# Low weight parts on VectorE, the front of batch 1 inside the last ranking of batch 0, and queries and keys assembled from the bank

**Profiler page.** The page is one execution under the profiler, slowest core; times in us unless marked ns, Lnnn a source line. Parts: engine busy times, 40 slices in busy tenths (PEclk is TensorE's granted clock), DMA queues, the critical chain, the costliest instruction groups (busy, mean ns, idle before and its releaser), DMA issues.

```text
span 1630.3 us, 21261 instructions
## 1 busy us (share of the span) xinstructions
PE 1382.2 (85%) x7248; PEld 928.8 (57%) x7248; DVE 1217.3 (75%) x2637; ACT 857.8 (53%) x1486; POOL 463.6 (28%) x358
## 2 busy tenths in 40 slices
PE   3458888898988988888889888876599999999997
PEld 2335565564565465465556455444477677776765
DVE  4968878878878978887887886424667967887775
ACT  3224764583583574475475475346255455555553
POOL 4000050050050041032023014005344544554554
PEclk8569999999999999999989999888699999999999
DMA  4000000000000000000000002000000000000000
GB/s 143 10 4 14 8 7 15 1 14 8 8 14 8 8 14 4 11 14 1 15 14 1 14 8 108 14 1 17 1 1 8 7 1 7 7 1 8 7 7 7
DMA packets 14955, 22.77 MB, mean 14 GB/s; under 512 B 7040, under 2 KB 7808, under 8 KB 14208
## 3 DMA queue, kind: packets, MB, share of 16 engines
q1 hardware_dynamic: 14848, 21.43, 4.5%
HBM read 10.66 MB, written 2.10 MB: 8 GB/s over the span
## 4 chain that ended last, share of the span: by engine, by line
PE 42%; DVE 37%; ACT 6%; issue 6%; POOL 4%; DMA 3%; SPq 2%; POOLq 0%; DVEq 0%; ACTq 0%
DVE nm L789 6%; DVE sc_sb L772 5%; DVE m L770 5%; PE S L1192 4%; PE S L1099 4%; PE S L1101 4%; PE S L1100 4%; PE S L1193 3%; DVE sc_sb L758 3%; PE V L1099 3%; PE S L1222 3%; PE S L1223 2%; PE V L1101 2%; PE V L1100 2%; POOL h_lo L385 2%
## 5 line engine op out<-in xcount | busy, mean ns | idle before, releaser
L412 POOL TENSOR_TENSOR h_lo<-hs_sb,h_hi 128x512 fp32r<-128x512 f32 x168 | 219.5, 1307 | 238.4 <-ACT h_hi L622 238.0
L489 ACT ACTIVATE scratch<-S 128x1024 f32<-128x1024 f32 (+3 forms) x256 | 174.6, 702 | 198.0 <-PE S L1223 194.9
L789 DVE TENSOR_REDUCE nm<-S 128x2 f32<-128x256 f32 (+3 forms) x256 | 201.6, 820 | 59.7 <-PE S L1193 58.0
L385 POOL TENSOR_TENSOR h_lo<-scratch,h_hi 128x512 fp32r<-128x512 f32 x128 | 169.1, 1331 | 137.5 <-ACT scratch L532 134.7
L1192 PE MATMUL S<-bad,nbig 128*128 128x384 bf16 (+3 forms) x512 | 162.1, 329 | 54.0 <-DVE nm L789 25.8
L1039 DVE TENSOR_TENSOR gu_sb<-sg_sb,S 128x512 f32<-128x512 f32 x168 | 114.8, 684 | 103.7 <-PE S L1101 65.9
L1193 PE MATMUL S<-k_g,q_m 128*128 128x384 f32 (+3 forms) x512 | 191.0, 458 | 0.0
L1223 PE MATMUL S<-q_m,k_g 128*128 128x256 f32 (+3 forms) x512 | 180.5, 430 | 0.0
L614 ACT ACTIVATE sg_sb<-S 128x512 f32<-128x512 f32 x168 | 100.3, 597 | 120.6 <-PE S L1101 120.3
L377 POOL TENSOR_TENSOR ve<-ms,rms_eps 128x4 f32<-128x4 f32 x8 | 3.6, 444 | 558.7 <-ACT aoT L517 558.7
L1222 PE MATMUL S<-badT,nbig 128*128 128x256 bf16 (+3 forms) x512 | 150.4, 309 | 12.8 <-DVE nm L789 7.9
(11 more groups left out here) (243 smaller groups left out, 3323.6 us busy)
## 6 DMA issues: line engine op xcount, KB each, us to landing
q_m<-q_g SPq DMA_DIRECT2D x128, 64.0 KB, 2.0
x_all<-in_x SPq DMA_DIRECT2D x8, 256.0 KB, 2.6
scratch<-in_w SPq DMA_DIRECT2D x2, 1024.0 KB, 5.9
q_m<-nmT SPq DMA_DIRECT2D x128, 2.0 KB, 1.7
out<-yout SPq DMA_DIRECT2D x8, 256.0 KB, 2.0
stage<-in_gate SPq DMA_DIRECT2D x1, 1344.0 KB, 5.8
stage<-in_up SPq DMA_DIRECT2D x1, 1344.0 KB, 8.6
stage<-in_down SPq DMA_DIRECT2D x1, 1344.0 KB, 11.3
```

What stands on the lines that cost most here:

```text
L385: nc.gpsimd.tensor_tensor(h_lo[:, n % HR, :], h_sb[:, n % HR, :], h_hi[:, n % HR, :].bitcast(F32), ALU.subtract).then_inc(lo_ready.sem, 1)
L412: nc.gpsimd.tensor_tensor(h2_lo[:, r, :], hs_sb[:, r, :], h2_hi[:, r, :].bitcast(F32), ALU.subtract).then_inc(lo2_ready.sem, 1)
L489: nc.scalar.activation(probs[:, e % 4, :, 0:w], S[:, 2 * p:2 * p + 2, 0:w], ACT.Exp, scale=SCALE)\
L789: nc.vector.tensor_reduce(nm[:, g, i, 2 * p:2 * p + 2], S[:, 2 * p:2 * p + 2, 0:n_i], AX.X, ALU.max, negate=True).then_inc(max_done.sem, 1)
```

**Starting point.**

| what | us |
|---|---|
| median of the timed runs | 1624.47 |
| the profiled execution's own time | 1632.19 |
| span of the profiled execution | 1630.3 |
| busy PE / DVE / ACT / POOL | 1382.2 / 1217.3 / 857.8 / 463.6 |
| mean granted TensorE clock | 0.925 |
| `parts` on ScalarE: rounded copy, median (x96) | 0.586 |
| `parts` on ScalarE: scaled and shifted copy, median (x96) | 0.786 |
| `assemble` on VectorE, median (x96) | 0.75 |
| first ranking operation of batch 0 starts at | 42.37 |
| one three-pass projection in the front of batch 1, from 101.07 | 1.53 |

**Task.**

```python
# x: 8 batches x 512 tokens x 128; each sublayer: x = x + layernorm(f(layernorm(x)))
def attention_and_experts(x):                  # first sublayer
    xn = rmsnorm(x, norm1_w)
    q, k, v = heads(xn @ wq), heads(xn @ wk), heads(xn @ wv)   # 16 heads of 8
    qI, kI, wI = xn @ idx_wq, xn @ idx_wk, xn @ idx_ww         # 4 index heads of 64
    idx = einsum('bth,bths->bts', wI, relu(einsum('bthd,bsd->bths', qI, kI)))
    mask = the 64 largest of idx in each row, causal
    x = x + softmax(where(mask, q k^T / sqrt(8), -1e9)) v @ wo
    ff = top-2-of-4 experts, gelu(xn2 @ w1 + b1) @ w2 + b2     # xn2 = rmsnorm(x, norm2_w)
    return x + ff
def experts_2(x):                              # second sublayer
    # 8 experts of width 336, silu(x gate^T) * (x up^T), weighted by router and actor
```

**Change tried.** The low parts of w1 and w2 are made on VectorE instead of GpSimd, between the split of batch 0's transposed input and its index queries; ScalarE casts w2's high part before the parts of batch 0. The front of batch 1 on VectorE stands between rounds of batch 0's last ranking; the transposes of batch 0's mask move into the first maximum stage of body(0). `parts` writes one rounded copy (four buffers instead of two) and `assemble` reads that and the PSUM bank, whose release to TensorE is now signalled by VectorE (`split_done`); every wait on `split_tu` on TensorE becomes a wait on `split_done` with the same count.

```diff
@@ GpSimd
-            for n, (_, cols, hi, lo) in enumerate(SPLIT1[1:], 1):
-                pool.wait_ge(weights_hi.sem, n + 2)
-                nc.gpsimd.tensor_tensor(lo, stage1[:, n % 2, 0:cols], hi.bitcast(F32), ALU.subtract)\
-                    .then_inc(moe_weights_lo.sem, 1)
@@ ScalarE
             weights_high(1)
+            weights_high(2)
             act.wait_ge(filled.sem, 6)
             def parts(b, n):
-                c = C_SPLIT + 3 * (0 if n < HI else 1 if n < HI + G else 2)
-                src = split_bank(n)
+                src, hi = split_bank(n), kq_t[:, n % 4, :].bitcast(F32R)
                 act.wait_ge(split_ps.sem, split_ps.at(b, n + 1))
-                if n >= 2:
-                    act.wait_ge(split_done.sem, split_done.at(b, n - 1))
-                nc.scalar.copy(kq_t[:, n % 2, :].bitcast(F32R), src)
-                nc.scalar.activation(kq_u[:, n % 2, :], src, ACT.Identity, bias=sm1[:, c + 2:c + 3],
-                                     scale=sm1[:, c + 1:c + 2]).then_inc(split_tu.sem, 1)
+                if n >= 4:
+                    act.wait_ge(split_done.sem, split_done.at(b, n - 3))
+                if HI <= n < HI + G:
+                    ins = nc.scalar.activation(hi, src, ACT.Identity, bias=sm1[:, C_SPLIT + 3:C_SPLIT + 4])
+                else:
+                    ins = nc.scalar.copy(hi, src)
+                ins.then_inc(split_hi.sem, 1)
...
             index_keys(0)
-            weights_high(2)
...
-            masks_in(0)
             for n in range(HI):
                 parts(1, n)
             index_keys(1)
+            masks_in(0)
@@ VectorE
             def assemble(b, n):
-                c = C_SPLIT + 3 * (0 if n < HI else 1 if n < HI + G else 2)
+                c = C_SPLIT + (0 if n < HI else 1 if n < HI + G else 2)
                 dst = qi[:, n, :] if n < HI else (k_g if n < HI + G else q_g)[:, (n - HI) % G, :]
-                dve.wait_ge(split_tu.sem, split_tu.at(b, n + 1))
-                nc.vector.scalar_tensor_tensor(dst, kq_t[:, n % 2, :], sm1[:, c:c + 1], kq_u[:, n % 2, :], ALU.mult, ALU.add)\
+                dve.wait_ge(split_hi.sem, split_hi.at(b, n + 1))
+                nc.vector.scalar_tensor_tensor(dst, kq_t[:, n % 4, :], sm1[:, c:c + 1], split_bank(n), ALU.mult, ALU.add)\
                   .then_inc(split_done.sem, 1)
...
-            front(0)
+            norm_split(0)
+            for n, (_, cols, hi, lo) in enumerate(SPLIT1[1:], 1):
+                dve.wait_ge(weights_hi.sem, n + 2)
+                nc.vector.tensor_tensor(lo, stage1[:, n % 2, 0:cols], hi.bitcast(F32), ALU.subtract)\
+                  .then_inc(moe_weights_lo.sem, 1)
+                if n == 1:
+                    index_weights(0)
+            for n in range(HI):
+                assemble(0, n)
+            index_keys(0)
             norm(1)
-            for i in range(NT):
+            for i in range(NT - 1):
                 rank_keys(0, i)
                 pick(0, i)
                 for n in (HI + 2 * i, HI + 2 * i + 1):
                     assemble(0, n)
-            front(1)
+            rank_keys(0, NT - 1)
+            for n in (NSPLIT - 2, NSPLIT - 1):
+                assemble(0, n)
+            norm_split(1)
+            rounds(sc_sb[:, :], 2)
+            index_weights(1)
+            assemble(1, 0)
+            assemble(1, 1)
+            rounds(sc_sb[:, :], 2)
+            assemble(1, 2)
+            assemble(1, 3)
+            index_keys(1)
+            pick(0, NT - 1, 4)
@@ TensorE
             def norm_transpose(b):
                 pe.wait_ge(xn_ready.sem, xn_ready.at(b, 1))
-                if b >= 1:
+                if b == 1:
+                    pe.wait_ge(split_done.sem, split_done.at(0, NSPLIT))
+                elif b >= 2:
                     pe.wait_ge(badT_ready.sem, badT_ready.at(b - 1, NT))
...
                 if n >= 2:
-                    pe.wait_ge(split_tu.sem, split_tu.at(b, n - 1))
+                    pe.wait_ge(split_done.sem, split_done.at(b, n - 1))
                 project(split_bank(n), QI + P * n).then_inc(split_ps.sem, 1)
...
             def mask_transpose(b):
                 pe.wait_ge(bad_ready.sem, bad_ready.at(b, NT))
-                pe.wait_ge(split_tu.sem, split_tu.at(b, NSPLIT))
+                pe.wait_ge(split_done.sem, split_done.at(b, NSPLIT))
+                if b == 0:
+                    pe.wait_ge(split_done.sem, split_done.at(1, HI))
+                    pe.wait_ge(kb_ready.sem, kb_ready.at(1, 1))
...
-                        if g == 0 and (i, p) == (1, 1) and b >= 1:
-                            expert_transpose(b - 1)
+                        if g == 0 and (i, p) == (1, 1):
+                            if b >= 1:
+                                expert_transpose(b - 1)
+                            else:
+                                mask_transpose(0)
...
-            mask_transpose(0)
             x_front(1)
```

More of the change, by code:

```diff
@@ L50 @@
 C_SPLIT = C_B2 + E1
-C_GW = C_SPLIT + 9
+C_GW = C_SPLIT + 4
 N_SMALL1 = C_GW + E1
@@ L117, in build @@
         NSPLIT = HI + 2 * G
-        split_ps, split_tu, split_done = sig("split_ps", NSPLIT), sig("split_tu", NSPLIT), sig("split_done", NSPLIT)
+        split_ps, split_hi, split_done = sig("split_ps", NSPLIT), sig("split_hi", NSPLIT), sig("split_done", NSPLIT)
         NIDX = NT * HI
@@ L170, in build @@
         kb = sb("kb", [P, T], F32R)
-        kq_t = sb("kq_t", [P, 2, T])
+        kq_t = sb("kq_t", [P, 4, T])
         w1_hi = sb("w1_hi", [P, E1 * F1], F32R)
@@ L211, in build @@
         sc_sb = sb("sc_sb", [P, T])
-        kq_u = sb("kq_u", [P, 2, T])
         rec = sb("rec", [P, NT, R])
@@ L1131, in index_project @@
                 if n >= 2:
-                    pe.wait_ge(split_tu.sem, split_tu.at(b, n - 1))
+                    pe.wait_ge(split_done.sem, split_done.at(b, n - 1))
                 project(split_bank(n), QI + P * n).then_inc(split_ps.sem, 1)
             def index_keys(b):
-                pe.wait_ge(split_tu.sem, split_tu.at(b, HI - 1))
+                pe.wait_ge(split_done.sem, split_done.at(b, HI - 1))
                 project(V[:, 1, :], KI).then_inc(ki_ps.sem, 1)
@@ L1141, in index_logits @@
                 if i == 0:
+                    if b == 1:
+                        pe.wait_ge(badT_ready.sem, badT_ready.at(0, NT))
                     pe.wait_ge(split_done.sem, split_done.at(b, HI))
@@ L1155, in key_query @@
                 elif n == HI + G + 1:
-                    pe.wait_ge(split_tu.sem, split_tu.at(b, HI + G))
+                    pe.wait_ge(split_done.sem, split_done.at(b, HI + G))
                 project(split_bank(n), (WK if n < HI + G else WQ) + P * ((n - HI) % G)).then_inc(split_ps.sem, 1)
@@ L1296, in hidden @@
                     elif ahead:
-                        pe.wait_ge(split_tu.sem, split_tu.at(b + 1, HI + 1 + n))
+                        pe.wait_ge(split_done.sem, split_done.at(b + 1, HI + 1 + n))
                     c = slice(P * n, P * n + P)
@@ L1305, in expert_sum @@
                     elif m == 0 and ahead:
-                        pe.wait_ge(split_tu.sem, split_tu.at(b + 1, HI + G + 1 + e))
+                        pe.wait_ge(split_done.sem, split_done.at(b + 1, HI + G + 1 + e))
                     pe.wait_ge(lo_ready.sem, lo_ready.at(b, n + 1))
@@ L1502, in _layouts @@
     one = lambda m: col(np.where(m, 1.0, 0.0).astype(np.float32))
-    sign = lambda hi, lo: col((np.where(hi, 1.0, 0.0) - np.where(lo, 1.0, 0.0)).astype(np.float32))
     k_lo, q_lo, i_lo = part == 1, part == 2, np.arange(P) >= DI
-    split = np.concatenate([sign(~i_lo, i_lo), one(i_lo), one(rows < 0),
-                            sign((part == 0) | (part == 2), k_lo), one(k_lo), one(rows == 3 * DH),
-                            sign(part < 2, q_lo), one(q_lo), one(rows < 0)], 1)
+    ones = rows == 3 * DH
+    split = np.concatenate([-one(i_lo), one(ones) - one(k_lo), -one(q_lo), one(ones)], 1)
     small1 = pad(P, N_SMALL1,
```

**Effect.** The edit saved 1.5% of the run time.

The changed kernel takes 1601.33 us, median of four runs (1598.51 to 1605.84), against 1625.15 us for the kernel before in the same comparison: the ratio is 0.9854, 95% interval 0.9817 to 0.9892, 23.8 us less. The forecast was 1618 us with a range from 1606 to 1629.

What follows compares the result with a forecast made beforehand. VectorE's list order sets the pace up to about 110 us, then expert stages alternate between TensorE, ScalarE and VectorE. Sum: 1624.5 + 4 (start) - 5 + 1 (tail, transposes) - 5.4 - 1 (bodies, relief) = 1618 us, range 1606 to 1629.

Steps and rivals of the forecast that it cites:

- the start: Start, batch 0: w2 subtraction (about 2.3 us) ahead of the index queries delays the ranking to about 46, 4 us later.
- the bodies: Expert stage: shift activation (0.80) leaves each chain bank to query; 0.9 us per batch for six batches, 5.4 us saved.
- The tail of the front: Last mask to first row maximum: 15.8 us become 11, 5 saved; mask transposes in the maximum stage give back almost 1.
- ScalarE's relief elsewhere: Bodies: about 1 us saved in all; most of ScalarE's 8 us per batch is off the path.
- The term that was there: Bodies: 5.4 us from the shift activation leaving the chains, and about 1 for ScalarE's relief elsewhere.
- The term that was put at nothing: Query assembly in the bodies: the forecast's sum has no term for its operand's move from SBUF to the bank.
- The strongest rival named ahead: Seven batches: TensorE waits about 1.2 us each for VectorE-freed banks; start loses 6, ends at 1633; chance of slower 0.12.

**Why the prediction was wrong.**

The forecast was 1618 us; 1601.33 was measured, below the range. The direction was right, and the start came out as forecast; the bodies were forecast at little more than a quarter of their gain, 6.4 us of 23. The expert stretch is here the part of a body from the addition of the attention's output to the last addition of an expert's output.

- The start would lose 4 us to the w2 subtraction standing ahead of the index queries. Right: the subtraction took 2.29 us (2.3 forecast), the ranking began at 46.0 us (46 forecast) instead of 42.4.
- The tail of the front would win 5 us, and start and tail would cancel. The sum was right: the first row maximum came at 108.1 instead of 108.9 us, the attention's output of the first body at 186.8 instead of 186.7. In part that was luck: with the moved work alone the first row maximum came at 105.6 us, and the new assembly took 2.5 us of this back, a price that stood in a rival and in no term of the sum. The moved work alone, without the new assembly, took 1623.05 us, 0.9994 of the kernel before with an interval from 0.9972 to 1.0016.
- The bodies would win 0.9 us each in six bodies, because a query need no longer wait for ScalarE's second activation, plus 1 us altogether for ScalarE's relief elsewhere. This is the step that failed: the expert stretch became 3.3 us shorter in the mean of seven bodies, 23 us in all. The term that was there, 6.4 us, was near: with the second activation back the stretches lose 8.3 us, though 5.5 of them are a collision that the forecast did not have. The term that was put at nothing is the operand that moves from SBUF to the PSUM bank: taken from SBUF again it costs 13 us. The new parts and assembly alone, with the start as before, took 1599.09 us and thus gave the whole gain.

The main cause of the measured outcome is that collisions between VectorE and GpSimd disappear from the expert stretch. In these traces an assembly or an expert addition on VectorE with both tensor operands in SBUF that starts while GpSimd subtracts is held until GpSimd's instruction is over. Before, the last two query assemblies of a body took 3.37 us together for that reason; reading one operand from the PSUM bank they take 1.40 us beside the same three subtractions. GpSimd's small addition behind the attention, held by an assembly, falls from 0.48 to 0.20 us. With nothing changed in the new kernel's instructions but that second operand, taken from SBUF again, both numbers return (3.40 and 0.48 us) and the time is 1611.74 us, 10.4 us of the 23.8. The Trainium skill has the rule: by "SBUF — State Buffer", section "Who interferes with whom", a VectorE instruction with two SBUF inputs contends with a GpSimd instruction that reads SBUF, and one with at most one SBUF input, outside the two-port modes, does not. By that rule, the traces agree, with 1.77 us for a held assembly against 0.74.

The second part is ScalarE's relief, and it too works mostly through a collision. The forecast had its chain right: a shorter way from bank to query lets VectorE come to the third expert's output earlier. What it left out stands in the row behind that output in the trace of before: the addition that follows took 1.59 us beside GpSimd's last subtraction, and takes 0.69 when it comes ahead of it. In six of six bodies before it was held, in none after, and in six of six again when the second activation was put back on ScalarE, which cost 12.8 us in time (1614.16 us) and 1.18 us per body in the trace; the held addition is 0.91 us in each of six bodies. The operand from SBUF cost 1.85 us per body in the trace; 1.85 + 1.18 = 3.0 us of the 3.3 are accounted for by the two runs.

The reason for the miss was in the numbers read ahead of it: the assembly was priced at its median of 0.75 us before and after, so that the move of an operand from SBUF to the bank seemed free, while its longest instance was 1.77 us and the pair at 336.75 us stood in the timeline with 3.37. The same kind of hold had been read in the start, where four small normalising operations of VectorE took 9.54 us beside GpSimd's subtractions (1.11 us for the same four in the front of batch 0), and was not looked for in the bodies.

The clock is a smaller, dependent part. In five of seven bodies of the new kernel TensorE goes through the 12 small products of the router mostly at 2.4 GHz (granted clock 0.84 to 1.00), in 1.25 to 1.5 us; before, six of seven took 2.0 to 2.4 us, mostly at 1.2 GHz (0.50 to 0.62). The new kernel enters them sooner, as its wait for the second norm is 0.95 us instead of 1.23 in the body that was compared. Given filler products in three waits of each of these bodies, the old kernel has 1.25 us in every one and takes 1618.58 us, 0.9960 of its time (0.9942 to 0.9978). About two thirds of that is in the measured gain: the mean of the products fell from 2.12 to 1.56 us. The clock cannot be the main cause: with the fillers, at a granted clock of 1.00 throughout, the old kernel's expert stretch still took 47.3 us, and the new one's 44.3 us in a body at 0.96. By "TensorE: Matmul & The Clock Gate" of the Trainium skill, section "What's actually happening", the gate follows how busy the array has been; the filled waits agree with that.

The strongest rival named ahead, TensorE waiting for VectorE to free the banks, is real only where nothing overlaps: with the new parts and assembly alone the first row maximum came at 110.4 us instead of 108.9, and the mask transposes there wait 1.33 us for the last two query assemblies. In the bodies of the new kernel TensorE has no wait that an assembly ends.

Of the 26.3 us between the two profiled spans, 5.6 lie between the loops, where nothing was changed, and belong to no part of the change as far as is known. VectorE's subtraction of 136 columns there took 5.93 us before and 0.29 after. Timeline of the kernel before, 1138 to 1148 us, VectorE and then GpSimd:

```profile
1138.83 2.94 DVE L953 TENSOR_TENSOR gate_lo<-stage,gate_hi 128x2688 fp32r<-128x2688 f32 x1
1141.70 5.93 DVE L1078 TENSOR_TENSOR ra_lo<-sm,ra_hi 128x136 fp32r<-128x136 f32 x1
...
1139.82 7.65 POOL L418 TENSOR_TENSOR down_lo<-stage,down_hi 128x2688 fp32r<-128x2688 f32 x1 [1.57 <-ACT down_hi L583]
```

and of the kernel after, 1118 to 1130 us:

```profile
1118.17 2.95 DVE L963 TENSOR_TENSOR gate_lo<-stage,gate_hi 128x2688 fp32r<-128x2688 f32 x1
1121.04 0.29 DVE L1088 TENSOR_TENSOR ra_lo<-sm,ra_hi 128x136 fp32r<-128x136 f32 x1
...
1123.88 6.00 DVE L963 TENSOR_TENSOR up_lo<-stage,up_hi 128x2688 fp32r<-128x2688 f32 x1
...
1119.17 7.90 POOL L413 TENSOR_TENSOR down_lo<-stage,down_hi 128x2688 fp32r<-128x2688 f32 x1 [1.57 <-ACT down_hi L579]
```

GpSimd wants to start during VectorE's first subtraction. When that ends, either GpSimd goes first and the small subtraction, which TensorE waits for, is held for 5.7 us, or VectorE's small one slips in and only the third, which nothing waits for then, is held. Of the seven kernels' traces three show the small subtraction held (before, the second activation back, the filler products) and four do not. Whether the change tilts it was not tried; the timed runs of one kernel spread over 5 to 16 us, and this may be part of it. Without these 5.6 us the two traces differ by 20.7 us, where the medians differ by 23.8; how many of the timed runs had the hold is not known, so up to 5.6 us of the comparison can be due to it.

**What to carry to other kernels.**

Before pricing an operation of VectorE at its median, look at its longest instance and at what GpSimd does at that moment; where GpSimd works in the same stretch, give a VectorE operation that combines two tensors one of them from PSUM, or set it where GpSimd is idle. A chain shortened on a third engine (ScalarE here) can be worth more than its own length when it lets an operation pass ahead of such a collision. Work moved within an exposed start pays only if its input is there in time: here the subtraction waited for a weight cast at 30.67 us, and held up assemblies that had run at 24 to 29 us before.

**What the runs showed of the hardware.**

- The hold lasts to the end of the other engine's instruction, however small the held one: 136 columns took 5.93 us beside a GpSimd subtraction of 2688 columns, and 0.29 us otherwise.
- The one that comes second is held. The assembly that started at 333.18 us, ahead of GpSimd's power at 333.35, kept its 0.75 us and the power took 2.07 instead of 1.64; the pair that came behind GpSimd's subtraction took 3.37.
- Not every operation is held. The replace operation between the assemblies (336.16 us), with one tensor operand in SBUF, kept its 0.68 us beside the same GpSimd work. But one tensor operand is no safeguard in general: of the four normalising operations (128x128, one tensor operand in SBUF) at 32.91 us before, two took 4.57 and 4.53 us beside GpSimd's subtractions, and the other two 0.33 and 0.34.
- Reading the bank costs VectorE nothing here: 0.74 us for 128x512 from PSUM and 0.75 from SBUF when undisturbed.
- The granted clock makes an attention stretch (start of the last expert addition to the end of the addition of the next attention's output) differ by some microseconds between bodies of one execution. In the seven traces, bodies 1 to 6, it took 79.5 to 80.8 us at a granted clock of 1.00, 80.8 to 81.5 at 0.98, 82.3 to 82.9 at 0.96, and 83.9 and 84.2 at 0.94. The longest is body(5)'s of the kernel after, whose row in the windows view (us, busy PE, PEld, DVE, ACT, POOL, granted clock, DMA share, GB/s) is the first; the second is the same attention of the kernel before, 79.6 us long:

```profile
734.80:817.50 82.70, 73.02 (x469) 41.86 (x469) 67.48 (x157) 34.36 (x59) 1.01 (x1) 0.94 0.03 8
752.50:832.00 79.50, 69.68 (x475) 39.88 (x476) 68.38 (x158) 34.91 (x60) 1.01 (x1) 1.00 0.04 8
```
